# Sixteen-expert FFN with top-2 routing: sample 0's first unit of parts placed in SBUF directly, and the first and last stages reordered

## What was changed

It does the following, by place:

- Sample 0's unit 0 of `parts` is filled by sixteen transfers of 32 partitions from SBUF to SBUF, eight issued by SyncE and eight by ScalarE; unit 1 of sample 0 still goes through DRAM. The waits that counted the stores of that unit are changed to match.
- Sample 3's inputs are loaded ahead of the store of sample 0's routing table and of the loads of `wb`.
- A `wb` load is one transfer of 128 partitions where it was four of 32; the first unit's is four transfers (one a block) where it was twelve.
- VectorE, in block 1, weights block 0 ahead of `normalise(2)` and of the choice steps of sample 1, which are spread anew over blocks 1 to 4; sample 1's routing table is turned in block 4, not 5.
- At the end, sample 14's second projection runs in the small stage of block g = 5, not g = 7, GpSimd's last bias goes with it, and the last sample's first projection matmuls stand behind the last experts, not ahead; the last pair is projected ahead of `mixT`, not behind it.

```diff
+PLACES = 16 * 4 * HPT
+FIRST_STEPS = {1: (5, 9), 2: (9, 13), 3: (13, 19), 4: (19, 19)}
...
     if p == 0:
         return FIRST_PAIR[g]
+    if p == SAMPLES - 1 and g in (5, 7):
+        return ("project1", p - 1) if g == 5 else (None, None)
...
+def turned_in(k):
+
+    if k in (0, 4):
+        return k // 4
+    s = k // BLOCKS + 1
+    return s if k % BLOCKS == 5 and s > 1 and real(s) else None
...
+        def place(eng, c, part, r, rows):
+
+            for a in range(HPT):
+                first = 2 * HD * r + HD * part
+                eng.dma_start(parts[c][first:first + HD, a * TOK:(a + 1) * TOK].bitcast(F32),
+                              rows[HD * a:HD * (a + 1)].bitcast(F32)).then_inc(parts_placed[c], 16)
...
@@ block.sync @@
+            def place_first_parts():
+                sp.wait_ge(first_hi_ready, 1)
+                place(sp, 0, 0, 0, hi[0][:, 0])
+                sp.wait_ge(lo_ready, 1)
+                place(sp, 0, 1, 0, lo[0][:, 0])
...
             def load_wb(s, c):
...
-                for a in range(HPT):
-                    first = (c * HPT + a) * EXPERTS
-                    src = route_d[s, first:first + EXPERTS].rearrange("(b e) t -> b (e t)", b=1).to_broadcast([HD, GROUPS * COLS])
-                    sp.dma_start(wb[c][HD * a:HD * (a + 1)].rearrange("p g t -> p (g t)"), src).then_inc(wb_loaded[c], 16)
+                first = c * HPT * EXPERTS
+                rows = route_d[s, first:first + HPT * EXPERTS].rearrange("(a b e) t -> a b (e t)", a=HPT, b=1)
+                sp.dma_start(wb[c][:].rearrange("p g t -> p (g t)"), rows.to_broadcast([HPT, HD, GROUPS * COLS])).then_inc(wb_loaded[c], 16)
 
             def load_first_wb():
                 sp.wait_ge(route_stored, 16)
-                for i, (g, end) in enumerate(((0, 1), (1, 2), (2, GROUPS))):
-                    for a in range(HPT):
-                        first = a * EXPERTS
-                        src = route_d[0, first + g * GE:first + end * GE].rearrange("(b e) t -> b (e t)", b=1).to_broadcast([HD, (end - g) * COLS])
-                        sp.dma_start(wb[0][HD * a:HD * (a + 1), g:end].rearrange("p g t -> p (g t)"), src).then_inc(wb_group[i], 16)
+                for g in range(GROUPS):
+                    rows = route_d[0, 0:HPT * EXPERTS].rearrange("(a b e) t -> a b (e t)", a=HPT, b=1)
+                    sp.dma_start(wb[0][:, g], rows[:, :, g * COLS:(g + 1) * COLS].to_broadcast([HPT, HD, COLS])).then_inc(wb_group[g], 16)
...
             load_sample(2)
+            place_first_parts()
             store_first_parts()
-            load_parts(0, 0)
             load_parts(0, 1)
             store_parts(1)
+            load_sample(3)
             store_route(0)
             load_first_wb()
-
             load_wb(0, 1)
-            load_sample(3)
             load_parts(1, 0)
...
@@ block.gpsimd @@
-                    if g == 7 and p == SAMPLES - 1:
+                    if g == 5 and p == SAMPLES - 1:
                         bias_residual(p)
...
@@ block.scalar: first_high_parts @@
                     nc.scalar.activation(hi[0][:, c], hT[0][:, c], ACT.Identity).then_inc(first_hi_ready, 1)
+                    if c == 0:
+                        act.wait_ge(first_hi_ready, 1)
+                        place(act, 0, 0, 1, hi[0][:, 0])
+                act.wait_ge(lo_ready, 1)
+                place(act, 0, 1, 1, lo[0][:, 0])
...
@@ block.vector @@
-                    if g == 5 and real(p + 1):
+                    if g == 5 and p > 0 and real(p + 1):
                         keep_route(p + 1)
                     if k == 1:
-                        choose(1, *STEPS[0])
-                        normalise(2)
-                        choose(1, *STEPS[1])
                         weight(0, 0)
                         weight(0, 1)
-                    elif k > 1 and real(p + 1 + (g > 4)):
+                        normalise(2)
+                    if 0 < k < 5:
+                        choose(1, *FIRST_STEPS[g])
+                    elif k > 4 and real(p + 1 + (g > 4)):
                         choose(p + 1 + (g > 4), *STEPS[g])
+                    if k == 4:
+                        keep_route(1)
...
@@ block.tensor @@
+            def project_rows(rows, t, c, start=False, stop=False):
+                return nc.tensor.matmul(last_project[t], rows[:, t * P:(t + 1) * P], wo_s[:, c], start=start, stop=stop)
...
             def finish_projection():
+                take(("last", 0))
+                pe.wait_ge(summed, SUMS * (CC * SAMPLES - 1))
+                project_last(mixT[(SAMPLES - 1) % 2][:, 0], 0, start=True)
                 pe.wait_ge(weighted, 2 * LAST - 1)
                 for j in range(2):
                     project_last(wout[:, GROUPS - 1, j * TOK:(j + 1) * TOK], 1)
+                for t in range(T2):
+                    pe.wait_ge(last_paired, t + 1)
+                    project_rows(last_pair, t, 1)
                 pe.wait_ge(summed, SUMS * (CC * SAMPLES - 1) + SUMS - 2)
-                project_last(mixT[(SAMPLES - 1) % 2][:, 1], 1)
-                project_last(last_pair, 1, stop=True)
+                for t in range(T2):
+                    project_rows(mixT[(SAMPLES - 1) % 2][:, 1], t, 1, stop=True).then_inc(last_projected, 1)
...
                 if n % EXPERTS == 0:
-                    pe.wait_ge(parts_loaded[c], 32 * (s + 1))
+                    if n == 0:
+                        pe.wait_ge(parts_placed[0], PLACES)
+                    else:
+                        pe.wait_ge(parts_loaded[c], 32 * (s + c))
...
-                else:
-                    take(("last", 0))
-                    pe.wait_ge(summed, SUMS * (CC * SAMPLES - 1))
-                    project_last(mixT[(SAMPLES - 1) % 2][:, 0], 0, start=True)
...
-                if k == 0:
-                    turn_route(0)
-                if k % BLOCKS == 5 and real(k // BLOCKS + 1):
-                    turn_route(k // BLOCKS + 1)
+                if turned_in(k) is not None:
+                    turn_route(turned_in(k))
             finish_projection()
```

More of the change, by code:

```diff
@@ L99, in ring_order @@
             small(next(uses) % 4, key)
-        if k == 0 or (k % BLOCKS == 5 and real(k // BLOCKS + 1)):
-            key = ("route", 0 if k == 0 else k // BLOCKS + 1)
+        if turned_in(k) is not None:
+            key = ("route", turned_in(k))
             if small_stages(k):
@@ L190, in build @@
         parts_loaded = [sem(f"parts_loaded{i}") for i in range(CC)]
+        parts_placed = [sem("parts_placed0")]
         wb_loaded = [sem(f"wb_loaded{i}") for i in range(CC)]
-        wb_group = [sem(f"wb_group{g}") for g in range(3)]
+        wb_group = [sem(f"wb_group{g}") for g in range(GROUPS)]
         emb_loaded = sem("emb_loaded")
@@ L265, in store_parts @@
                     sp.dma_start(parts_d[s, c, 1].rearrange("d a t -> a d t"), lo[s % 2][:, c].bitcast(F32)).then_inc(parts_stored[s % 2][c], 16)
-            def store_first_parts():
[L268 to L272, removed]
+            def place_first_parts():
[3 more added lines that the diff above has]
+                place(sp, 0, 1, 0, lo[0][:, 0])
+            def store_first_parts():
+                sp.wait_ge(first_hi_ready, 2)
+                sp.dma_start(parts_d[0, 1, 0].rearrange("d a t -> a d t"), hi[0][:, 1].bitcast(F32)).then_inc(parts_stored[0][1], 16)
+                sp.wait_ge(lo_ready, 2)
+                sp.dma_start(parts_d[0, 1, 1].rearrange("d a t -> a d t"), lo[0][:, 1].bitcast(F32)).then_inc(parts_stored[0][1], 16)
             def load_parts(s, c):
-                sp.wait_ge(parts_stored[s % 2][c], 32 * (s // 2 + 1))
+                sp.wait_ge(parts_stored[s % 2][c], 32 * (s // 2 + (s % 2 == 1 or c == 1)))
                 at_least(sp, hidden_done, EXPERTS * (CC * (s - 1) + c + 1))
@@ L383, in low_parts @@
                         pool.wait_ge(hi_ready, s)
-                    at_least(pool, parts_stored[s % 2][c], 32 * (s // 2))
+                    if s == 2 and c == 0:
+                        pool.wait_ge(parts_placed[0], PLACES)
+                    else:
+                        at_least(pool, parts_stored[s % 2][c], 32 * (s // 2 - (s % 2 == 0 and c == 0)))
                     nc.gpsimd.tensor_tensor(lo[s % 2][:, c], hT[s % 2][:, c], hi[s % 2][:, c].bitcast(F32), ALU.subtract).then_inc(lo_ready, 1)
@@ L460, in high_parts @@
                 for c in range(CC):
-                    at_least(act, parts_stored[s % 2][c], 32 * (s // 2))
+                    if s == 2 and c == 0:
+                        act.wait_ge(parts_placed[0], PLACES)
+                    else:
+                        at_least(act, parts_stored[s % 2][c], 32 * (s // 2 - (s % 2 == 0 and c == 0)))
                 nc.scalar.activation(hi[s % 2][:].rearrange("p c t -> p (c t)"), hT[s % 2][:].rearrange("p c t -> p (c t)"),
@@ L675, in weight @@
                 if u == 0 and h == 0:
-                    dve.wait_ge(wb_group[min(g, 2)], 16 * HPT)
+                    dve.wait_ge(wb_group[g], 16)
```

(10 more changed lines are left out.)

## The program it belongs to

```python
h = adapter(x, profile)          # per sample: x + relu(x@Wd+bd)@Wu + bu, layer norm with scale and shift
h = h @ Wm + bm                  # (16, 256, 256); 8 heads of 32 columns, so t = 32768 rows of 32
w = softmax(t @ expert_emb)      # 16 experts
topw, topi = top_k(w, 2)
hmid = gelu(einsum('td,edi->tei', t, W1) + b1)     # every expert, 128 hidden columns each
eo = einsum('tei,eio->teo', hmid, W2) + b2
comb = sum over the two chosen experts of eo * topw
out = x + comb.reshape(16, 256, 256) @ Wo + bo
```

## The kernel as it stood

| | before |
|---|---|
| median of three executions | 669.31 us |
| the profiled execution: its time, its span | 668.97 us, 667.2 us |
| granted TensorE clock over the span, share of full | 0.982 |
| PE busy (share, instructions) | 634.7 us (95%, x5740) |
| ACT busy | 555.3 us (83%, x570) |
| DVE busy | 536.9 us (80%, x1070) |
| POOL busy | 401.1 us (60%, x388) |
| DMA bytes, mean rate | 116.48 MB, 175 GB/s |

### Its profile

How to read it: one execution, slowest core, us unless ns; L and a number is a source line. 1 busy time by engine, 2 the same in 40 slices (tenths; PEclk the granted TensorE clock), 3 DMA queues, 4 the chain that set the end, 5 groups by cost and what they waited for, 6 DMA issues and landing times.

```text
span 667.2 us, 14928 instructions
## 1 busy us (share of the span) xinstructions
PE 634.7 (95%) x5740; PEld 403.8 (61%) x5740; DVE 536.9 (80%) x1070; ACT 555.3 (83%) x570; POOL 401.1 (60%) x388
## 2 busy tenths in 40 slices
PE   4667999989999999999999999999999999999998
PEld 2444656656666666666666666666666666665655
DVE  1875688878988989898898989888898988978444
ACT  1463898969898989989898988888988888999994
POOL 2314466646666757666675666667666666666564
PEclk9888999989999999999999999999999999999999
DMA  7669199796949779595968869595886859395940
GB/s 202 194 167 209 40 223 177 180 223 166 224 132 230 189 162 218 144 213 153 221 173 190 216 140 218 142 224 153 204 212 141 182 131 220 92 221 120 210 92 33
DMA packets 39737, 116.48 MB, mean 175 GB/s; under 512 B 5746, under 2 KB 26610, under 8 KB 35442
## 3 DMA queue, kind: packets, MB, share of 16 engines
q1 hardware_dynamic: 39666, 115.52, 73.1%
HBM read 100.82 MB, written 14.68 MB: 173 GB/s over the span
## 4 chain that ended last, share of the span: by engine, by line
PE 84%; DMA 7%; SPq 3%; issue 2%; ACT 2%; DVE 1%; POOL 1%; DVEq 0%; POOLq 0%; ACTq 0%
PE psum L874 34%; PE psum L883 32%; PE psum L842 4%; PE psum L810 4%; PE psum L779 3%; PE psum L824 2%; PE psum L788 2%; DMA xT<-in_xt 2%; DMA wb<-route_scratch 2%; ACT hid L495 1%; DMA route_scratch<-routeT 1%; SPq L265 1%; PE psum L801 1%; SPq L301 1%; DMA parts<-parts_scratch 1%
## 5 line engine op out<-in xcount | busy, mean ns | idle before, releaser
L495 ACT ACTIVATE hid<-psum,b_s 128x1024 f32<-128x1024 f32 x512 | 530.9, 1121 | 70.4 <-PE psum L874 70.4
L403 POOL TENSOR_TENSOR total<-total,wout 128x512 f32<-128x512 f32 x190 | 247.8, 1304 | 152.8 <-DVE wout L684 138.5
L874 PE MATMUL psum<-parts,w_s 128*128 128x512 f32 x1024 | 289.8, 423 | 11.4 <-DVE wout L684 8.9
L684 DVE SCALAR_TENSOR_TENSOR wout<-psum,b_s,wb 128x256 f32<-128x256 f32 x512 | 220.8, 478 | 86.5 <-PE psum L883 82.8
L883 PE MATMUL psum<-hid,w_s 128*32 128x256 f32 x4096 | 249.1, 383 | 0.0
L874 PEld LDWEIGHTS psum<-parts,w_s 128*128 128x128 f32 x1024 | 186.4, 191 | 68.6 <-ACT hid L495 18.0
L883 PEld LDWEIGHTS psum<-hid,w_s 128*32 128x32 f32 x4096 | 120.4, 110 | 114.7 <-ACT hid L495 45.2
L398 POOL TENSOR_TENSOR total<-wout 128x512 f32<-128x512 f32 x32 | 41.3, 1290 | 50.0 <-DVE wout L684 49.8
L810 PE MATMUL psum<-ynT,wm_s 128*128 128x256 f32 x128 | 37.4, 420 | 1.6 <-DVE ldiff L580 1.6
L385 POOL TENSOR_TENSOR lo<-hT,hi 128x256 fp32r<-128x256 f32 x32 | 23.6, 759 | 23.9 <-ACT hi L462 23.4
L842 PE MATMUL psum<-wo_s,mixT 128*128 128x256 f32 x120 | 33.9, 405 | 0.0
(11 more groups left out here) (61 smaller groups left out, 418.4 us busy)
## 6 DMA issues: line engine op xcount, KB each, us to landing
wb<-route_scratch SPq DMA_DIRECT2D x124, 512.0 KB, 8.9
parts<-parts_scratch SPq DMA_DIRECT2D x64, 256.0 KB, 6.3
xT<-in_xt SPq DMA_DIRECT2D x16, 256.0 KB, 12.9
pf<-in_prof SPq DMA_DIRECT2D x16, 256.0 KB, 12.0
xin<-in_x SPq DMA_DIRECT2D x16, 256.0 KB, 13.1
parts_scratch<-hi SPq DMA_DIRECT2D x32, 128.0 KB
parts_scratch<-lo SPq DMA_DIRECT2D x32, 128.0 KB
out_rows<-fin SPq DMA_DIRECT2D x15, 256.0 KB, 5.9
```

The source lines that it names most:

```text
L403: nc.gpsimd.tensor_tensor(total[:], total[:], wout[:, g, h * HALF:(h + 1) * HALF], ALU.add).then_inc(summed, 1)
L495: nc.scalar.activation(hid[k % 2][:, j], hidden_banks(n), ACT.Gelu, bias=b1_s[:, e:e + 1]).then_inc(gelu_done, 1)
L684: last = nc.vector.scalar_tensor_tensor(out=wout[:, g, at:at + TOK], in0=expert_bank(k, h)[:, j * TOK:(j + 1) * TOK], scalar=b2_s[:, e:e + 1],
L874: last = nc.tensor.matmul(hidden_banks(n)[:, cols], w1_s[:, e], parts[c][:, cols], start=True, stop=True)
```

## Timing with the edit

The edit cost 89.7% of the run time.

The changed kernel took 1275.36 us (median of four executions, 1260.35 to 1292.41) against 669.74 us before; the ratio is 1.8967, 95% interval 1.8807 to 1.9128. The prediction was 659 us. The execution profiled took 1292.41 us, the longest of the four.

A forecast was written before the change was run, and what follows sets the result against it. TensorE hardly idles from the fifth slice on, so only waits of the first 70 us and the end's order count; 0.7 + 4.2 + 4.8 + 1.7 = 11.4 us, less 1 us backlog, gives 659 us, range 655 to 664.5.

The forecast's parts named there:

- the strongest way to slower: 31 later units: the single 128-partition wb transfer lands slower than four of 32; 1.2 us beyond hiding each adds 37 us; slower 0.08.
- The parts of the first unit, placed directly: Start: direct transfers land block 0's parts earlier, but the turning of the routing table still waits for VectorE; about 0.7 us gained.
- The slack that the prediction counted on: Start: ScalarE's eight issues delay it ahead of the gelus; the slack before the routing table's turning should cover them.
- Weighting block 0 ahead of the choice steps: Block 0: TensorE's 6.67 us wait shrinks by 4.2 us, if the routing row lands by about 44.
- Sample 3's loads moved ahead: Ahead of down(3): inputs issued before the routing table is ready land in time, removing TensorE's idle wait; 4.8 us gained.
- A backlog of DMA in units 1 to 4: Units 1 to 4: TensorE comes ten microseconds earlier and meets DMA backlog; 1 us taken off the gains.
- The end: Last experts: begin without waiting behind two projections, 1.9 us saved, less a little for GpSimd's last mix; 1.7 us gained.

## Review

### Why the prediction was wrong

**The main cause.** The change also merges the four `wb` loads of 32 partitions into one of 128, whose source runs over 4 heads first. Such a transfer uses 4 of the 16 DMA engines: while hardly anything else moved, their busy share was 0.23 and four packets were under way at a time, where sixteen were in the kernel before. A load of 2 MB took 40.74 us, where a unit of work lasts some 19.5 us; VectorE waited for the load, and TensorE for VectorE, 569.1 us in all. The merge alone, put into the kernel before, gave 1297.44 us; the changed kernel with the loads back in four took 659.21 us; a single transfer of the same 2 MB with a slowest dimension of 128 (one head's row for all 128 partitions, which leaves out the other three heads' weights) took 658.95 us; and with two transfers, each with a slowest dimension of 2, the share was 0.14 and the kernel took 1897.47 us.

**The step that failed.** The sum of the prediction has no term for the 31 merged `wb` loads of the later units: it put their cost at nothing, without a reason, taking a merged transfer to be at least as quick as its parts. The runs show 555.0 us more idle time of TensorE in its place, 17.9 us for each of the 31 loads, and 68.1 us more busy time of its matmuls, at a lower clock. The prediction did name a slow merged transfer as the strongest way to slower, at 8%, but put 1.2 us on each unit by supposition (and its 659 and 37 us make 696, not the 695 it states). Four engines instead of sixteen would have given, as an estimate from the page before, 4 x 8.9 = 36 us a load (8.9 us is the median landing of a 512 KB transfer with all four of a load on their way together); that is nearly twice a unit, hence a time about double. The 8.9 us was on the page before (count, KB each, median us to landing):

```profile
wb<-route_scratch SPq DMA_DIRECT2D x124, 512.0 KB, 8.9
```

What was missed is to ask how many engines a transfer of these dimensions gets. The Trainium skill states it ("DMA: Bandwidth & Descriptors", "Rules for kernel authors"): a leading broadcast or short outermost dimension confines the whole transfer to as many engines, so put one that is a multiple of 16 outermost. The four measured shapes agree: slowest dimensions 32 and 128 kept the kernel at 659 us, 4 and 2 gave 1275 and 1897 us.

**The rest of the sum** can be judged in the kernel with the loads back in four, which took 659.21 us. That this is the predicted 659 is chance: of the four gains forecast, the first can't be told from the spread of the start, the second was a loss, the third was larger than forecast and the fourth absent, and where 1 us was taken off for a backlog of DMA, 4.0 us were gained.

- The parts of the first unit, placed directly: forecast 0.7 us, since the turning of the routing table waits for VectorE. TensorE began the turning at 36.59 us, 0.3 us before the 36.90 of the kernel before; in the changed kernel it was 35.55. Starts differ by that much: the kernel before with the merge alone began it at 39.82. TensorE's wait for the parts (2.28 us) is gone, but another took its place. ScalarE's issues cost it 2.5 us for four, twice, and moved its `ynT` for sample 1 from 24.24 to 27.16; the heads matmuls, which before began at 25.83, waited 2.86 us for it and began at 28.23, so block 0 began at 31.45 against 31.62. The slack that the prediction counted on covered the issues and was used up by them.

- Weighting block 0 ahead of the choice steps: forecast 4.2 us, if the rows of the table land by about 44 us. They let VectorE begin only at 49.69. TensorE's wait grew from 6.67 to 8.34 us, and it went on 1.6 us later (51.41 for 49.80); by the heads matmuls ahead of sample 3 it was 2.2 us late (60.87 for 58.67), since the first matmuls by W2 behind the longer wait took 3.02 us for 2.43. VectorE was ready sooner, but the table was not: SyncE, busy with sample 3's loads, issued its store 2.8 us later, and the first `wb` load went out 4.9 us after the store where it had been 1.7, with sample 3's bytes on the way ahead of it.

The issue queue of SyncE, before and then with the loads back in four (the store of the table, and the first `wb` load that waits for it):

```profile
37.77 0.34 SPq L283 DMA_DIRECT2D route_scratch<-routeT  x1
39.50 6.28 SPq L301 DMA_DIRECT2D wb<-route_scratch  x12
```

```profile
39.23 0.90 SPq L272 DMA_DIRECT2D pf<-in_prof  x2
40.56 0.81 SPq L308 DMA_DIRECT2D route_scratch<-routeT  x1
45.47 7.71 SPq L326 DMA_DIRECT2D wb<-route_scratch  x16
49.69 1.66 DVE L719 SCALAR_TENSOR_TENSOR wout<-psum,b_s,wb 128x256 f32<-128x256 f32 x4 [5.83 <-DMA wb<-route_scratch]
```

From the start of the store to the first `wb` issue: 1.73 us before, 4.91 us now.

- Sample 3's loads moved ahead: forecast 4.8 us for the wait of 4.85 us. The gain is 7.6 us: TensorE was 2.2 us late before this point and 5.4 us early behind it (heads at 71.88, now 66.52). Beyond the wait it is the clock: the first two groups of matmuls behind it took 2.05 and 3.95 us before, and the same ones 1.03 and 2.21 us now. Before, after that wait, the stretch read 0.51 of full clock, the lower of TensorE's two levels (1.2 and 2.4 GHz); now 1.00:

```profile
64.70:70.00 5.30, 5.30 (x12) 3.75 (x12) 0.00 (x0) 2.88 (x4) 1.23 (x2) 0.51 0.10 21
```

```profile
64.00:70.00 6.00, 6.00 (x58) 3.77 (x60) 4.36 (x11) 5.12 (x6) 4.17 (x6) 1.00 0.51 120
```

- A backlog of DMA in units 1 to 4: I took 1 us off. There was a wait of this kind in the kernel before, not in my rows, and it went away; with the slow clock behind it (0.65 in the second line) this gave 4.0 us (TensorE's lead grew from 5.66 us at the heads matmuls of 133.97 to 9.66 us at those of 142.76):

```profile
138.25 2.07 PE L874 MATMUL psum<-parts,w_s 128*128 128x512 f32 x4 [2.23 <-DVE wout L684]
...
138.30:143.00 4.70, 4.70 (x37) 2.47 (x38) 3.18 (x6) 2.12 (x2) 2.64 (x4) 0.65 1.04 216
```

- The end: forecast 1.7 us, measured none. From the start of the experts of block 126 to the end of the span it was 12.37 us before (667.2 - 654.83) and 11.30 now (657.3 - 646.00), but 1.06 us of the 1.07 is sample 14's second projection, which TensorE now does two blocks earlier, where it has no idle time either. The prediction counted work that was moved as work removed.

Together: -2.2 + 7.6 + 4.0, and 0.3 us by which the lead grew between the heads matmuls of 71.88 and those of 133.97, make 9.7 us of the 9.9 us between the spans. In between, one group of 32 matmuls by W2 took 2.39 us before and 1.93 now.

### What to carry to other kernels

Before merging transfers, write down the slowest dimension of both sides: a merge that puts a dimension of 4 ahead of a broadcast gives up three quarters of the DMA engines. A landing time from the profile, times 16 over the number of engines, against the length of the work that hides it, prices the risk at once: 8.9 us gives 36 us on four engines and 71 us on two, where 40.74 and 66.6 us were measured. And moving work off the end of a kernel gains only where the engine idles at the place it goes to.

### What was not expected of the hardware

- Behind the transfers on few engines, SyncE's issues became slow too: the load of a sample's `xT` took a median of 15.7 us and up to 18.0 us to issue in the changed kernel, where the median of the same line is 0.42 us in the kernel before. One such place:

```profile
434.95 0.57 SPq L317 DMA_DIRECT2D wb<-route_scratch  x1
435.56 17.32 SPq L259 DMA_DIRECT2D xT<-in_xt  x1
452.93 8.29 SPq L264 DMA_DIRECT2D xin<-in_x  x1
```

- With all 128 destination partitions reading one row of DRAM, the DMA engines were busy for 0.52 of the time, against 0.78 with four rows in four transfers, at 185 and 187 GB/s: the same bytes took a third less engine time. A 16 KB packet took a median of 611 ns there, and 1281 ns with four rows in four transfers. Whether the single row or the single transfer does this was not tried.
